# A vision-transformer block: transposes of the next h ahead of the next keys, and a wait one partial product later

## The diff under test

In iteration t the transposes of the h of unit t + 2 are issued ahead of the first keys of unit t + 1, and no longer behind them. Within `first_keys` the wait for gT_ok stands ahead of the second partial product, and no longer ahead of the first.

```diff
--- before.py
+++ after.py
@@ -530,10 +530,10 @@
                     pe.wait_ge(w2_in, 16)
                     pe.wait_ge(bb_in, 16)
                     pe.wait_ge(lb_in, 16)
-                if u >= TILES:
-                    pe.wait_ge(gT_ok, u - TILES + 1)
                 parts = projection(u)
                 for i, (w, a) in enumerate(parts):
+                    if i == 1 and u >= TILES:
+                        pe.wait_ge(gT_ok, u - TILES + 1)
                     last = pe.matmul(CX[:, K1:K1 + P], w[:, KC:KC + P], a, start=(i == 0), stop=(i == len(parts) - 1))
                 last.then_inc(k1_ps, 1)
 
@@ -667,9 +667,9 @@
                 if gated(t + 1):
                     turn_gated(t + 1)
                 scores(t)
-                first_keys(t + 1)
                 if t + 1 < LAST:
                     turn_h(t + 2)
+                first_keys(t + 1)
                 if t >= 1:
                     output(t - 1)
             queries_keys(LAST, BC)
```

## What the kernel has to compute

```python
h = patches(x) @ W + b + pos                      # 512 tokens x 192
q, k, v = heads(h @ Wq.T + bq, ...)               # 12 heads of 16
h = layernorm(h + softmax(q @ k.T / 4 + mask) @ v @ Wo.T + bo)
p = softmax(h @ Wg.T + bg)                        # 8 experts
c = p kept at its two greatest, else 0
hw = (h @ A.T + ba) * c                           # rank 16 for each expert
qkv = h @ Wqkv.T + bqkv + 2 * (hw @ Bm.T + c @ bb)
out = layernorm(h + attention(qkv) @ Wproj.T + bproj)
```

## Baseline

| | us |
|---|---|
| median of 3 runs | 68.96 |
| lowest and highest | 68.52, 69.1 |
| profiled execution | 68.33 |
| its span in the profile | 66.1 |
| TensorE matmul busy | 57.6 (87%) |
| VectorE busy | 43.0 (65%) |
| ScalarE busy | 30.1 (45%) |
| GpSimd busy | 26.4 (40%) |

### One profiled run, no edit

The page is one execution under the profiler, slowest core; times in us unless marked ns, Lnnn a source line. Parts: engine busy times, 40 slices in busy tenths (PEclk is TensorE's granted clock), DMA queues, the critical chain, the costliest instruction groups (busy, mean ns, idle before and its releaser), DMA issues.

```text
span 66.1 us, 1867 instructions
## 1 busy us (share of the span) xinstructions
PE 57.6 (87%) x729; PEld 49.6 (75%) x729; DVE 43.0 (65%) x128; ACT 30.1 (45%) x97; POOL 26.4 (40%) x53
## 2 busy tenths in 40 slices
PE   3999999999899998697799979998999999989400
PEld 3999997876685985595599749976997697879300
DVE  3800000541495987978987798789878995988640
ACT  0090000336599486255593559356924794150000
POOL 6997002104206038407900780078008807900540
PEclk9999999999999999999999999999999999999999
DMA  0899999960000000000000000000000010010011
GB/s 0 236 404 410 350 298 263 286 151 10 0 0 0 0 10 0 0 0 0 0 10 5 5 0 0 0 10 0 0 0 0 10 59 0 0 59 10 0 59 59
DMA packets 2730, 4.47 MB, mean 68 GB/s; under 512 B 281, under 2 KB 1753, under 8 KB 2722
## 3 DMA queue, kind: packets, MB, share of 16 engines
q1 hardware_dynamic: 2002, 2.95, 15.3%
q10 hardware_dynamic: 720, 1.41, 6.1%
HBM read 3.96 MB, written 0.39 MB: 66 GB/s over the span
## 4 chain that ended last, share of the span: by engine, by line
PE 53%; DVE 20%; POOL 9%; issue 8%; ACT 5%; POOLq 1%; DVEq 0%
PE ps_cx L537 9%; PE ps_qk L548 7%; PE ps_y L636 6%; PE ps_t L488 5%; POOL kxb L235 5%; PE ps_qk L496 4%; PE ps_cx L496 3%; PE ps_v L496 3%; PE ps_g L573 3%; PE ps_t L509 3%; PE ps_y L496 2%; DVE st L405 2%; PE ps_cx L625 2%; PE ps_g L580 2%; DVE hw L439 2%
## 5 line engine op out<-in xcount | busy, mean ns | idle before, releaser
L235 POOL TENSOR_TENSOR kxb<-k,head 64x512 f32<-64x512 f32 x8 | 8.3, 1033 | 26.0 <-ACT k L281 26.0
L297 ACT ACTIVATE vy<-ps_v 32x192 f32<-32x192 f32 x30 | 9.8, 327 | 0.4
L548 PE MATMUL ps_qk<-hT,weights 97*128 97x128 f32 (+2 forms) x60 | 8.6, 274 | 0.0
L548 PEld LDWEIGHTS ps_qk<-hT,weights 97*128 97x128 f32 (+2 forms) x60 | 7.9, 190 | 0.0
L562 PE MATMUL ps_v<-weights,hT 97*128 97x192 f32 (+2 forms) x32 | 6.6, 329 | 0.0
L248 POOL TENSOR_SCALAR h<-y,mv,rstd 128x192 f32<-128x192 f32 x6 | 6.2, 1026 | 0.7
L537 PE MATMUL ps_cx<-hT,weights 97*128 97x128 f32 (+2 forms) x32 | 5.5, 295 | 1.0 <-DVE cx L376 0.3
L537 PEld LDWEIGHTS ps_cx<-hT,weights 97*128 97x128 f32 (+2 forms) x32 | 4.2, 189 | 2.9 <-issue 2.5
L488 PE MATMUL ps_t<-idle 128*128 128x128 bf16 x59 | 5.4, 268 | 1.0 <-DVE idle L443 1.0
L353 DVE TENSOR_TENSOR h<-ps_qk,pos 128x192 f32<-128x192 f32 x1 | 0.4, 358 | 8.8 <-PE ps_qk L496 8.8
L362 DVE TENSOR_REDUCE top<-ps_s 128x12 f32<-128x384 f32 x8 | 4.3, 544 | 2.3 <-PE ps_s L607 2.3
(11 more groups left out here) (103 smaller groups left out, 121.5 us busy)
## 6 DMA issues: line engine op xcount, KB each, us to landing
xw<-in_xw ACTq DMA_DIRECT2D x3, 352.0 KB, 6.1
xw<-in_xw SPq DMA_DIRECT2D x2, 352.0 KB, 5.0
weights<-in_w SPq DMA_DIRECT2D x2, 288.0 KB, 8.0
weights<-in_w SPq DMA_DIRECT2D x1, 576.0 KB, 9.6
out<-h SPq DMA_DIRECT2D x4, 96.0 KB, 1.6
lb<-in_lb SPq DMA_DIRECT2D x1, 288.0 KB, 7.8
xw<-in_xw SPq DMA_DIRECT2D x1, 224.0 KB, 3.1
posb<-in_posb ACTq DMA_DIRECT2D x1, 192.0 KB, 8.4
```

Of the source, the lines that this page charges most:

```text
L235: pool.tensor_tensor(kxb[:, u], k2[:, u].unsqueeze(1).to_broadcast([DB, GROUP, P]), head4[0:DB].unsqueeze(2).to_broadcast([DB, GROUP, P]), ...
L297: last = act.activation(vy[32 * m:32 * m + 32, u % 2, :, m, 0:HD], V[32 * m:32 * m + 32, 0:D].rearrange("p (h d) -> p h d", h=HEADS), ACT. ...
L548: last = pe.matmul(out[:, c:c + P], w[:, c:c + P], a, start=(i == 0), stop=(i == len(parts) - 1))
```

## A guess before measuring

TensorE's own stream was taken to bound the loop, broken per gated iteration by the wait for gT. Losses of 0.68 + 0.41 + 0.40 + 0.62 = 2.1 us, less iteration 6's gain, net about 1.85, gave 70.8 us, range 69.9 to 71.4.

## Timing with the edit

The edit cost 4.1% of the run time.

The changed kernel is slower. Medians are 71.51 us (70.86 to 71.63, 4 runs) against 68.74 us (68.11 to 69.1, 4 runs) of the kernel before, ratio 1.0411, 95% interval 1.0356 to 1.0466. Timed once more on another occasion it was 70.35 us against 68.45 us, ratio 1.0274 (1.0206 to 1.0341). The two intervals don't overlap: the medians differ by 2.77 us in the first timing and by 1.90 in the second, and why they do is part of what follows. The profiled execution took 70.86 us with a span of 68.7 us, 2.6 us over the span before, and its mean granted clock was 0.998.

The account below looks back on a forecast made before the run.

Parts of the forecast that it names:

- The main cause: Iterations 2 to 5: moved transposes wait for GpSimd's normalised h, not ready when the scores end; TensorE restarts 0.40 to 0.68 us later.
- The adding up: GpSimd's chain starts with the copy of k, behind TensorE's query and key products, so losses add up to 2.1 us.
- The terms: Later TensorE restarts from waiting for h: 0.68 us in iteration 2, then 0.41, 0.40 and 0.62 in iterations 3 to 5.
- The later wait in the last gated iteration: Iteration 6, without transposes: the keys' first partial product goes ahead of gT, gaining at most 0.3, likely 0.2 us.
- The first iterations: Iterations 0 and 1: the transposes wait for no normalised h, so the new order should be neutral.
- The step that failed: Loop total: 2.1 us of waits less iteration 6's gain, net about 1.85 us; no term for TensorE's clock.
- The strongest way to the other side: GpSimd's records end late, h is ready before the scores end; some 0.2 us gained in each of four iterations, 68.1 us.

## Looking back

### Why the prediction was right in its mechanism and too low in its time

The forecast was 70.8 us, slower than 68.96, within 69.9 to 71.4; the first timing gave 71.51 and a second one 70.35. The cause of the loss is that TensorE stands empty for GpSimd's normalised h ahead of the moved transposes; in part of the executions a fall of its clock comes on top.

**The main cause held.** The forecast said that the moved transposes would wait for the normalised h, which GpSimd finishes after the scores have ended. The trace shows TensorE idle for 3.4 us in four waits for it (before, it had idled 1.0 us ahead of the first keys and 0.6 ahead of the transposes), and the loop with its end 1.71 us longer. With the transposes reading data that was ready long before, and so other results in the second layer, the changed kernel took 67.2 us against 68.66 of the one before, and the kernel before with the same edit 67.96. By a trace of each, the new order then gains 0.9 us in the loop. With the later wait alone, in the old order, the kernel took 68.35 us. The loss is the wait, not the order and not the moved semaphore wait.

**The adding up held.** The forecast said that GpSimd's chain starts from TensorE's own products, so each delay is kept. From ScalarE's copy of the keys k, where GpSimd's chain starts, to the transposes are 3.42 us, and from there through TensorE's products to the next copy 3.59. That makes a loop of 7.01 us, and two neighbouring periods measured 7.01 each, against 6.63 and 6.42 before.

**The terms.** For the four iterations whose transposes wait the forecast had 0.68, 0.41, 0.40 and 0.62; measured were 0.45, 0.40, 0.38 and 0.59. The first was mis-sized: 0.68 us is the length of a row of the timeline, and such rows overlap their neighbours, while the chain of the kernel after gives these four products 0.45 us. The later wait in the last gated iteration gave 0.09 us where 0.2 was forecast. The first iterations, forecast as neutral, gave 0.09, and the end cost 0.07. In all: about 1.85 forecast (its terms with the 0.2 make 1.91), 1.71 measured in a trace whose clock stayed up until TensorE was done.

**The step that failed** is the sum's end: it stopped at the waits and took TensorE to run after them as before. It put what comes behind them at nothing, without a reason. In iteration 2 TensorE's idle time ahead of the transposes grew from 0.61 to 1.56 us in one piece, and in part of the executions TensorE's granted clock then fell from 2.4 to 1.2 GHz (0.50 in the profile) for some 3.4 us (estimated from a mean of 0.50 over 28 to 30 us and 0.65 over 30 to 32). One such fall cost 1.66 us between two copies of k (8.01 against 6.35). Of 20 executions with that wait empty 9 had a mean clock of 0.976 or less; of 30 of changed kernels with it short or filled none had, and of 36 of the kernel before one. Eight of those nine took 71.41 us or more, and none of the other eleven over 70.92. The first timing had three such among four (0.951, 0.975, 0.951), and its median is 2.77 us over the kernel before, 1.06 beyond the waits. The second had one of six, and there the difference is 1.90. With 22 products whose results nobody reads put into the wait, the ratio was 1.025, what the waits alone give, and no mean clock was below 0.984; but six executions are few, since the unfilled kernel's second timing had only one low clock in six. That the fall made the excess of the first timing is inferred from the clocks and times, not seen: the one trace of that timing is of its execution at 0.998. Two of its means, 0.951, are lower than one such fall makes (0.971 and 0.973 in the traces), and where the rest was low isn't recorded. Some executions at 0.986 to 1.000 of other kernels were 1 us or more longer than the rest as well, so the clock is not the only thing that spreads the times.

The Trainium skill, "TensorE: Matmul & The Clock Gate", Part 1, says of TensorE's clock that "the default state is throttled, and activity releases the throttle", and that the same kernel can meet it at another phase in another run. The first agrees with the traces here: the clock fell behind a 1.57 us wait, in two traces of four with such a wait, and came back while TensorE worked without a break. For the second, one and the same program had its first copy of k at 16.40 us in one trace and at 15.28 in another, with pairs of embedding products 0.64 us apart at first in the one and 0.32 to 0.38 apart from their start in the other; but the granted clock reads 1.00 there in both, so that this was the gate isn't shown.

**The strongest way to the other side**, that GpSimd's records end late and h is there in time, did not come about: the transposes started 0.04 to 0.05 us behind the recorded end of h each time (41.49 against 41.45 in iteration 4).

### What to carry to other kernels

Before work is moved up in an engine's stream to fill a wait, read when its own input is ready. In iteration 4 of the kernel before, ScalarE's copy of the gate, for which TensorE waited, ended at 39.30 us and the filler's h at 39.79, so the filler became the longer wait. Filling pays only behind a producer that is early, so make h earlier first; with it early the same edit was worth 0.9 us in the loop. And where a change lengthens an empty wait of TensorE, price the clock behind it as well as the wait. Idle products in the wait went with clocks of 0.984 or more in all six executions here, and the first to the last copy of k took 40.71 us with them, 40.67 without.

### What was not expected of the hardware

In two traces a 1.57 us stretch in which TensorE had no work, between stretches that kept it nearly full, was followed by 1.2 GHz from about 28 us, 1 us after work had resumed (27.01 and 27.14), until between 31 and 32 us. In two other executions with a wait of 1.56 us the clock stayed at 1.00. Those two had a late first copy of k (16.40 and 16.14 us) and the two with the fall an early one (15.28 and 15.41). This also hides part of the cost: the fall took 1.66 us between two copies of k, yet the whole execution was only 0.57 us longer than the one without it (71.43 against 70.86), as its first copy came 1.12 us earlier. Whether the time of the wait in the run decides it is left open by four traces.
